# Routing three of four batches inside the attention turns of a two layer attention and expert kernel

### What is the reference?

```python
x = L0_attn_x                                          # (4, 1024, 128)
x = _layernorm(x + _L0_attn_ref(x, ...))               # 16 heads of 64, 2 null keys, ALiBi, causal, l2-normed q and k
x = _layernorm(x + _L0_ffn_ref(x, ...))                # 8 experts, I = 352
x = _layernorm(x + _L1_attn_ref(x, ...))               # attention over the 4 batches
x = _layernorm(x + _L1_ffn_ref(x, ...))                # 16 experts, top 2, and a shared one

def _L0_ffn_ref(hidden_states, router_w, gate_w, up_w, down_w):
    router_logits = jnp.einsum('sbh,eh->sbe', hidden_states, router_w)
    routing_indices = jnp.argmax(router_logits, axis=-1)
    out = jnp.zeros_like(hidden_states)
    for e in range(E):
        mask = (routing_indices == e)[..., None]
        xe = jnp.where(mask, hidden_states, 0.0)
        g = jnp.einsum('sbh,ih->sbi', xe, gate_w[e])
        u = jnp.einsum('sbh,ih->sbi', xe, up_w[e])
        out = out + jnp.where(mask, jnp.einsum('sbi,hi->sbh', _silu(g) * u, down_w[e]), 0.0)
    return out
```

### What was edited?

Batches 0, 1 and 2 are routed during the attention. Turns 5, 6, 9, 10, 13 and 14 each take half a batch (four tiles): VectorE takes statistics at step 2 and applies them at step 5; then come three more jobs on the shared banks, XR (four transposes), XL (router logits) and XK (ranks by a triangular matmul), with the choice of the expert and the place on VectorE behind XL and XK. GpSimd scatters the four tiles in the first steps of the next turn. The second block keeps the last batch alone, two groups instead of eight. The zero writes are put in another order: `xg` first, three pieces a turn, then `yg`, two pieces a turn. The constants of the routing are loaded at the start instead of in the second block.

```diff
+            HALF_AT = {NG * (b + 1) + 1 + g: (TT // NB * b + g, b, NB * g) for b in range(NB - 1) for g in range(TT // NB)}
...
             AT = {"P00": "0b", "P01": "0b", "P02": "1b", "P03": "2a", "N0": "3b", "T0": "4b", "V3": "4b", "P10": "5a", "P11": "5b",
-                  "P12": "6a", "P13": "6b", "V0": "7a", "V1": "8a", "N1": "8b", "T1": "9b", "V2": "9b", "E0": "10b",
-                  "R0": "11a", "S00": "12b", "S01": "12b", "S02": "13b", "S03": "13b", "E1": "14b",
-                  "R1": "15a", "S10": "16a", "S11": "16b", "S12": "18a", "S13": "18a"}
-            BANK = dict(zip(AT, (0, 1, 1, 0, 0, 0, 1, 1, 0, 1, 0, 1, 0, 1, 0, 1, 1, 0, 0, 1, 0, 1, 1, 0, 1, 0, 0, 1)))
+                  "P12": "6a", "P13": "6b", "V0": "7a", "XR": "7b", "V1": "8a", "N1": "8b", "T1": "9b", "V2": "9b", "E0": "10b",
+                  "R0": "11a", "S00": "12b", "S01": "12b", "S02": "13b", "S03": "13b", "XL": "14a", "E1": "14b",
+                  "R1": "15a", "XK": "15b", "S10": "16a", "S11": "16b", "S12": "18a", "S13": "18a"}
+            BANK = dict(zip(AT, (0, 1, 1, 0, 0, 0, 1, 1, 0, 1, 0, 1, 0, 0, 1, 0, 1, 1, 0, 0, 1, 0, 1, 0, 1, 0, 0, 1, 0, 0, 1)))
...
+            def jobs(n):
+                return [k for k in AT if k[0] != "X" or n - 1 in HALF_AT]
...
# sync, attention
+                for dst, src in ((routes, "c_route"), (tri, "c_tri")):
+                    sp.dma_start(dst[:], a[src].bitcast(dst.dtype)).then_inc(ld_r, 16)
...
-                    clear(t)
+                    for k in range(2 + 3 * t, min(5 + 3 * t, TURNS)):
+                        clear(xg, k, st_z)
+                    for k in range(max(0, 2 * (t - 5)), min(2 * (t - 4), TURNS)):
+                        clear(yg, k, st_zy)
...
# tensor, attention
+                def route_rows(n):
+                    m, b, first_tile = HALF_AT[n - 1]
+                    free_for_prep(n, "XR", False)
+                    pe.wait_ge(early.done, m + 1)
+                    for u in range(NB):
+                        last = nc.tensor.transpose(W[BANK["XR"]][:, u * P:(u + 1) * P], X[:, first_tile + u, b, :], idf[:])
+                    last.then_inc(prep_mm, 1)
+                def route_logits(n):
+                    free_for_prep(n, "XL", False)
+                    pe.wait_ge(prep_ev[BANK["XR"]], emptied(n, "XR"))
+                    for u in range(NB):
+                        last = nc.tensor.matmul(W[BANK["XL"]][:, u * E0:(u + 1) * E0], xtr[:, u * P:(u + 1) * P], rw0[:], start=True, stop=True)
+                    last.then_inc(prep_mm, 1)
+                def route_ranks(n):
+                    m, b, first_tile = HALF_AT[n - 1]
+                    free_for_prep(n, "XK", False)
+                    pe.wait_ge(rpick, 5 * m + 5)
+                    hot, w, wide = rhot[:].rearrange("p b e -> p (b e)"), W[BANK["XK"]], NB * E0
+                    nc.tensor.matmul(w[:, 0:wide], tri[:, 0, :], hot, start=True, stop=False)
+                    for u in range(1, NB):
+                        nc.tensor.matmul(w[:, u * E0:wide], tri[:, 1, :], hot[:, 0:wide - u * E0], start=False, stop=u == NB - 1)
+                    for u in range(NB):
+                        last = nc.tensor.matmul(w[:, wide:wide + E0], tri[:, 1, :], hot[:, u * E0:(u + 1) * E0], start=u == 0, stop=u == NB - 1)
+                    last.then_inc(prep_mm, 1)
...
# scalar: at step 7, xtr <- W[BANK["XR"]] (128x512), ahead of step 7's other jobs
+                    nc.scalar.copy(xtr[:], W[BANK["XR"]][:]).then_inc(prep_ev[BANK["XR"]], 1)
...
# vector, attention
+                def route_stats(t):
+                    m, b, first_tile = HALF_AT[t]
+                    dve.wait_ge(x_sum, PAST_SUM + 4 * NG * (b + 1))
+                    if m:
+                        dve.wait_ge(early.done, m)
+                    hold(dve)
+                    early.vector_stats(dve, X[:, first_tile:first_tile + NB, b], m)
+                def route_pick(n):
+                    m = HALF_AT[n - 1][0]
+                    dve.wait_ge(prep_mm, prepared(n, "XL"))
+                    if m:
+                        dve.wait_ge(rq_ok, m)
+                    hold(dve)
+                    rows = lambda x: x.rearrange("p (b e) -> p b e", e=E0)
+                    first_of(dve, rows(W[BANK["XL"]][:, 0:NB * E0]), rtop[:, 0], req[:], rkey[:], rtop[:, 1], rhot[:], rpick, m,
+                             rows(rank[:, 0:NB * E0]), E0)
+                    dve.sem_inc(prep_ev[BANK["XL"]], 1)
+                def route_place(n):
+                    m, b, first_tile = HALF_AT[n - 1]
+                    wide = NB * E0
+                    dve.wait_ge(prep_mm, prepared(n, "XK"))
+                    dve.wait_ge(rh_ok, m + 1)
+                    hold(dve)
+                    nc.vector.tensor_tensor(rspot[:, 0], W[BANK["XK"]][:, 0:wide].rearrange("p (b e) -> p b e", e=E0),
+                                            held[:].unsqueeze(1).broadcast_to([P, NB, E0]), ALU.add).then_inc(rp_ok, 1)
+                    dve.wait_ge(rp_ok, m + 1)
+                    hold(dve)
+                    nc.vector.tensor_tensor(held[:], held[:], W[BANK["XK"]][:, wide:wide + E0], ALU.add).then_inc(rh_ok, 1)
+                    nc.vector.tensor_tensor(rspot[:, 1], rspot[:, 0], rhot[:], ALU.mult).then_inc(rq_ok, 1)
+                    dve.wait_ge(rh_ok, m + 2)
+                    dve.sem_inc(prep_ev[BANK["XK"]], 1)
+                    dve.wait_ge(rq_ok, m + 1)
+                    with nc.allow_low_precision("row numbers"):
+                        nc.vector.tensor_reduce(place[:, first_tile:first_tile + NB, b], rspot[:, 1], AX.X, ALU.add).then_inc(rd_ok, 1)
...
+                        if t in HALF_AT and s == 2:
+                            route_stats(t)
+                        if t in HALF_AT and s == 5:
+                            route_apply(t)
...
# gpsimd, attention
+                def scatter(t, u):
+                    m, b, first_tile = HALF_AT[t]
+                    pool.wait_ge(rd_ok, m + 1)
+                    pool.wait_ge(st_z, 16 * TURNS)
+                    hold(pool)
+                    u += first_tile
+                    nc.gpsimd.indirect_dma_start(xg, bass.IndirectOffsetOnAxis(place[:, u, b:b + 1], 0), X[:, u, b, :], None).then_inc(put, 16)
...
+                        if s == 2 and t in HALF_AT:
+                            early.pool(pool, HALF_AT[t][0])
+                        if s < NB and t - 1 in HALF_AT:
+                            scatter(t - 1, s)
...
# second block: RG = TT // NB = 2 groups, last batch alone
-                for c in range(TT + 2):
-                    if c < TT:
-                        norms[c % 2].vector_apply(dve, X[:, c], X[:, c], nr(c))
-                    if c + 2 < TT:
-                        norms[c % 2].vector_stats(dve, X[:, c + 2], nr(c + 2))
-                    if 1 <= c <= TT:
+                for c in range(RG):
+                    norms[c].vector_stats(dve, group(c), nr(c))
+                for c in range(RG + 2):
+                    if c < RG:
+                        norms[c % 2].vector_apply(dve, group(c), group(c), nr(c))
+                    if 1 <= c <= RG:
                         pick_of(c - 1)
                     if c >= 2:
                         place_of(c - 2)
...
-                for c in range(TT):
-                    if c + 4 < TT:
-                        norms[c % 2].pool(pool, nr(c + 4))
+                for c in range(RG):
                     put_chunk(c)
```

More of the change, by code:

```diff
@@ L191, in pool @@
                 nc.gpsimd.tensor_tensor(self.rstd[:, self.slot(n)], self.vareps[:, self.slot(n)], half[:, 0, 0:NB], ALU.pow).then_inc(self.root, 1)
-        norm = Norm("norm", since=TT // 2)
-        norm1 = Norm("norm1", since=TT // 2)
+        norm = Norm("norm", since=1)
+        norm1 = Norm("norm1", since=1)
         norm2 = Norm("norm2")
@@ L201, in build, with first_of @@
         yg = nc.dram_tensor("yg", (E0 * FULL + GAP, D), F32).ap()
+        place = sb("place", [P, TT, NB], U32)
+        routes = sb("routes", [P, E0 + TT * NB + NBLK + E0 * E0])
+        eoff = routes[:, 0:E0]
+        tri = sb("tri", [P, 2, P], BF16)
+        held = sb("held", [P, E0])
+        ld_r, put = ctx.enter_context(nc.semaphore("ld_r")), ctx.enter_context(nc.semaphore("put"))
+        early = Norm("early")
+        def first_of(dve, vals, top, eq, key, mkey, hot, s, n, rk, w):
+            shape = [P, NB, w]
+            nc.vector.tensor_reduce(top, vals, AX.X, ALU.max).then_inc(s, 1)
+            dve.wait_ge(s, 5 * n + 1)
+            nc.vector.tensor_tensor(eq, vals, top.unsqueeze(2).broadcast_to(shape), ALU.is_equal).then_inc(s, 1)
+            dve.wait_ge(s, 5 * n + 2)
+            nc.vector.tensor_tensor(key, eq, rk, ALU.mult).then_inc(s, 1)
+            dve.wait_ge(s, 5 * n + 3)
+            nc.vector.tensor_reduce(mkey, key, AX.X, ALU.max).then_inc(s, 1)
+            dve.wait_ge(s, 5 * n + 4)
```

(117 more changed lines are left out.)

### What does the profiler show before the change?

How to read it: one execution, slowest core, us unless ns; L and a number is a source line. 1 busy time by engine, 2 the same in 40 slices (tenths; PEclk the granted TensorE clock), 3 DMA queues, 4 the chain that set the end, 5 groups by cost and what they waited for, 6 DMA issues and landing times. The chain is left out here.

```text
span 1777.2 us, 28181 instructions
## 1 busy us (share of the span) xinstructions
PE 1577.1 (89%) x8941; PEld 750.0 (42%) x8941; DVE 1037.9 (58%) x2399; ACT 775.1 (44%) x1364; POOL 592.5 (33%) x597
## 2 busy tenths in 40 slices
PE   5799999999999999999999999995479549888898
PEld 2344444444444434444444444433457434333332
DVE  4455656656566555655566646666623267777775
ACT  3345444445444544545445454442034234444432
POOL 4253451533515335254253451511700231110000
PEclk8799999999999999999999999997589759999999
DMA  3512020220211202102022020002211100000000
GB/s 104 169 34 69 1 69 4 78 69 1 69 28 42 81 1 69 52 18 69 1 69 69 1 69 1 4 1 97 91 47 55 42 15 6 13 12 7 12 6 13
DMA packets 106717, 73.77 MB, mean 42 GB/s; under 512 B 5249, under 2 KB 100761, under 8 KB 106318
## 3 DMA queue, kind: packets, MB, share of 16 engines
q1 hardware_dynamic: 104526, 67.76, 12.6%
q0 software_dynamic: 2048, 4.20, 0.8%
HBM read 24.23 MB, written 47.71 MB: 40 GB/s over the span
## 5 line engine op out<-in xcount | busy, mean ns | idle before, releaser
L741 ACT ACTIVATE P<-S,keyb 128x386 f32<-128x386 f32 (+7 forms) x512 | 296.5, 630 | 375.1 <-PE S L536 375.0
L532 PE MATMUL S<-QT,KT 64*128 64x512 f32 (+5 forms) x1792 | 381.5, 481 | 9.5 <-DVE KT L879 7.3
L1059 POOL TENSOR_TENSOR rn<-nm,half 128x12 f32<-128x12 f32 x128 | 302.0, 2364 | 88.8 <-DVE nm L816 85.4
L1082 POOL TENSOR_SCALAR_AFFINE_SELECT P<-P 128x256 f32<-128x256 f32 (+1 forms) x256 | 155.8, 609 | 527.2 <-ACT P L741 527.1
L914 DVE TENSOR_TENSOR Psum<-Psum,P 128x1796 f32<-128x1796 f32 (+7 forms) x256 | 281.8, 1101 | 38.0 <-PE O L557 18.3
L557 PE MATMUL O<-P,V 128*64 128x512 f32 (+5 forms) x1536 | 255.4, 436 | 3.4 <-POOL P L1082 3.4
L532 PEld LDWEIGHTS S<-QT,KT 64*128 64x128 f32 (+1 forms) x1792 | 159.1, 180 | 199.8 <-issue 190.8
L430 PE MATMUL W<-xT,wts 128*128 128x512 f32 x256 | 144.8, 662 | 9.7 <-DVE QT L875 7.2
L536 PE MATMUL S<-GQ,GK 64*128 64x512 bf16 (+5 forms) x896 | 151.4, 305 | 0.0
L936 DVE TENSOR_TENSOR part<-W,rden 128x512 f32<-128x512 f32 x128 | 82.4, 686 | 92.6 <-PE W L605 92.6
L557 PEld LDWEIGHTS O<-P,V 128*64 128x64 f32 (+1 forms) x1536 | 79.8, 135 | 110.5 <-issue 96.1
(11 more groups left out here) (218 smaller groups left out, 2159.5 us busy)
## 6 DMA issues: line engine op xcount, KB each, us to landing
xg<-zero SPq DMA_DIRECT2D x16, 1216.0 KB, 6.9
yg<-zero SPq DMA_DIRECT2D x16, 1216.0 KB, 10.5
wts<-in_w_qkv SPq DMA_DIRECT2D x16, 384.0 KB, 3.7
gu<-in_gu SPq DMA_DIRECT2D x1, 2816.0 KB, 9.3
xb<-xg SPq DMA_DIRECT2D x40, 64.0 KB, 1.8
yg<-yb SPq DMA_DIRECT2D x40, 64.0 KB, 1.6
X<-in_x SPq DMA_DIRECT2D x4, 512.0 KB, 4.5
wo<-in_w_out SPq DMA_DIRECT2D x16, 128.0 KB, 2.3
```

Source lines behind the costliest of these rows:

```text
L532: nc.tensor.matmul(S[hh][0:m, at + c:at + c + w], KT[d, r, p, jt * P:jt * P + m], QT[d, r, p, Q0[jt] + c:Q0[jt] + c + w], start=True, stop ...
L741: nc.scalar.activation(probs(p, jt)[0:m, hh, 0:n], S[hh][0:m, at:at + n], ACT.Exp, bias=keyb[0:m, r, (2 * p + hh) * NKT + jt:(2 * p + hh) ...
L1059: nc.gpsimd.tensor_tensor(rn[:, c, u], nm[:, c, u], powers, ALU.pow).then_inc(rn_ok, 1)
L1082: nc.gpsimd.affine_select(own, own, [[0, 2], [1, w]], ALU.is_ge, 0.0, base=NNULL if jt == 0 else 0, channel_multiplier=-1).then_inc(cut, 1)
```

### How fast was the old version?

| | |
|---|---|
| time, median of 3 runs | 1779.0 us (1776.77 to 1779.16) |
| profiled execution: its own time, its span | 1778.88 us, 1777.2 us |
| PE busy | 1577.1 us (89%) |
| DVE busy | 1037.9 us (58%) |
| ACT busy | 775.1 us (44%) |
| POOL busy | 592.5 us (33%) |
| mean granted TensorE clock | 0.932 |
| last sum into `X` of the attention, end | 1230.65 us |
| first load of an expert block, start | 1296.28 us |

### What was expected?

The prediction took TensorE to bound the attention turns and POOL's 32 scatters the stage behind them. From 1779 us, about 38 removed and 18 added gave 1759; it predicted 1758 us, range 1749 to 1769.

### Faster or slower?

The kernel now needs 1.6% less time.

The kernel after takes 1750.78 us (median of 4 runs, 1749.79 to 1751.88), the kernel before 1779.07 us: ratio 0.9842, 95% interval 0.9829 to 0.9855, 28.3 us less. The forecast was 1758 us, in a range of 1749 to 1769.

What follows compares the result with a forecast made beforehand.

Steps and rivals of the forecast that it cites:

- 24 scatters at 1.39 us leave the path, 33.3 us: Routing stage behind the attention, bound by POOL issuing 32 scatters: 24 leave the end path at 1.39 us each, 33.3 us.
- The constant's wait and fewer groups bring the first place 4.5 us sooner: Start of the routing stage: triangle constant's wait goes, about 2.5 us; six groups less bring the first place perhaps 2 sooner.
- GpSimd's four scatters and its root fit in its idle time: Attention turns: POOL's four scatters and one root, about 6 us a turn, fit in its idle time, 41.6 of 72 us.
- The turns grow by 18 us, 10 of TensorE work and 8 of hand-overs and serial VectorE operations: Six routed attention turns: 1.7 us TensorE work each, 10 us; hand-overs and serial picks and places 1.3 each, 8 us.
- a rival outcome: Routed turns: POOL waits for statistics, PE for five pick operations; 7 us or more each, 42 in six, 1784 us; slower 0.04.

### Why was the prediction right, and where its terms were off?

The kernel became 28.3 us faster (1779.07 to 1750.78 us, ratio 0.9842); 1758 us had been forecast, 1749 to 1769. The attention runs in turns of about 72 us; in the kernel after, six of them also take half a batch through the routing and are called routed turns here.

**The main cause.** The routing stage between the attention and the first expert block fell from 65.63 to 25.37 us, 40.3 us, because GpSimd issues eight scatters there instead of 32 and VectorE and TensorE make the places of two groups instead of eight. The attention grew by 13.3 us. Neither part of the move is enough alone: with 24 scatters left out of the kernel before, it took 1766.81 us, 12 us less, as the places and the block counting then end last; with the places made in the turns but all scatters issued behind them the stage was 48.8 us long, 16.8 us less than before and 23.4 more than after, and the time 1781.21 us in the median (1775.33 in the profiled execution).

**"24 scatters at 1.39 us leave the path, 33.3 us".** Right, with the places moved along: between the first and the last scatter 43.03 us became 9.11, 33.9 less.

**"The constant's wait and fewer groups bring the first place 4.5 us sooner".** Right in kind, a little small: 19.35 us became 13.0, 6.35 less. With only the constants loaded early and the zero writes reordered the stage was 2.3 us shorter, as forecast; that the rest is the work of the other groups, gone from ahead of the first place, is read from the traces and was not tested by itself.

**"GpSimd's four scatters and its root fit in its idle time".** Right: a routed turn with four scatters is 75.20 us, one without 75.13, and with all scatters taken out of the turns they stayed at 75.1 to 75.2 us.

**"The turns grow by 18 us, 10 of TensorE work and 8 of hand-overs and serial VectorE operations".** The sum was right, 6 x 2.95 = 17.7 us, its parts were not, and this is the step that failed; that the parts add up to the forecast is luck. The forecast took TensorE, busy 69.4 of 72 us, for the bound of the whole turn. With TensorE's part of the routing (transposes, router logits, ranks) done twice, 2.1 us more work a turn, a turn without a clock fall grew by 0.6 us only. Of the 10 us put down to TensorE about 4 are found, the four transposes in the first half of a turn (0.66 us). Behind them TensorE waits 0.58 us for ScalarE's copy out of the same bank, 3.5 us in six turns; this is read from the trace alone. The rest, 1.64 us in the second half of each turn, 9.8 us in six, is VectorE's serial work: near the end of a turn it is busy almost without a gap up to the last scaling of keys, 7.25 us before and 8.88 after, and the next turn's first scores wait for it. Releasing the bank of the router logits sooner took 0.46 us from TensorE's wait there and changed neither the turn nor the time (1751.22 us). Doing the five VectorE operations that choose the expert twice lengthened that stretch by 1.34 us in one turn and the half turn by 1.33. In the five other routed turns of that kernel TensorE waited 2.0 to 2.2 us there instead of 0.64 and lost its clock too, and the time rose by 31 us. The forecast named a rival outcome, that TensorE waits for the choice of the expert and a routed turn costs 7 us or more; these five turns reached that size (79.3 to 81.9 us against 72.25), the wait together with the clock.

**Not in the sum: the clock.** The forecast took a clock of 1.00 for every turn. In the kernel before, six turns end with 3.4 us at half clock (1.2 instead of 2.4 GHz) and are about 1.65 us longer; in the kernel after four do, and no routed turn is among them: 3.3 us of the gain. The same four turns fell in the kernel with the bank released sooner and in the profiled execution of the one with the scatters behind the turns. The falls come at the end of a turn, where TensorE waits for VectorE's copy of the ranks and the key scaling; but those waits do not tell which turn falls, as the same four microseconds, with TensorE busy 2.57 us at full clock, come before a fall in one turn of the kernel before and before none in the turn ahead of it. The Trainium skill, "TensorE: Matmul & The Clock Gate", Part 1, says that the gate is set "based on how busy the PE has been recently"; the trace with the doubled choice of the expert agrees in kind, as the clock fell to 0.52 for ten microseconds after a stretch in which TensorE had 1.30 us of work in four; the two equal stretches above show that such a share alone does not foretell a fall. That the routed turns' extra matmuls are what kept their clock up is argued and was not shown: with those matmuls doubled, three routed turns did show a fall.

The sum came to 1759 us, 8.2 above the measured time. In the profiles 2.3 us of that are the routing stage, 3.3 the clock, 0.3 the routed turns, 0.9 an earlier start of the turns, and 1.1 the expert layers, where nothing was changed and the other kernels' profiles differ by as much.

### What carries over to other kernels?

Moving work from a serial stage into a busy one pays by the stage it leaves only if every chain of that stage moves: here scatters alone gave 12 us, places alone nothing in the median (4 us in four of ten runs), both 28. Price the arrival not by the busiest engine of the turn but by the stretch into which the work is put: look for the engine that has no gap there, and count short serial operations on it in full: here 1.64 of the 2.95 us that a turn became longer. A longer wait for TensorE can cost several times itself when it takes the clock along: about 1.3 us of added operations made five half turns 4.1 to 5.1 us longer.

### What did the runs show of the hardware?

Scatters of 128 rows of 512 bytes leave GpSimd every 1.26 us (0.96 busy and 0.30 of issue) where they follow each other behind the attention; inside the turns one kept GpSimd busy for 0.97 to 2.34 us, 1.01 in the median. An operation on 128x32 fp32 numbers takes VectorE 0.19 us and comes 0.22 us after the one that it depends on, so the five in a row that choose the expert take 1.07 us. TensorE's clock fell at the ends of single turns although the turns are 97% busy, and a mean over a turn hides the 3.4 us at half clock. Of these windows of the kernel before, the first lies in a turn without a fall, the second has the same busy times and is followed by the third, with its fall (clock 0.65):

```profile
425.75:429.75 4.00, 2.57 (x26) 1.26 (x26) 3.97 (x6) 1.02 (x4) 2.54 (x3) 1.00 0.00 0
...
498.00:502.00 4.00, 2.57 (x26) 1.26 (x26) 3.97 (x6) 1.02 (x4) 2.54 (x3) 1.00 0.00 0
501.00:505.00 4.00, 3.49 (x14) 2.05 (x14) 1.61 (x3) 0.40 (x2) 1.15 (x3) 0.65 0.00 0
```

Two of the changed kernels, the one with the scatters behind the turns and the one that chooses the expert twice, spread over 13 us in ten runs each, where the kernel before spreads over 5 in 36 and the kernel after over 2 in four. In both the slower runs have the lower mean clock: 0.933 to 0.936 against 0.940 in the first, 0.926 at 1787 us against 0.934 at 1774 us in the second. Why it was lower stays open.
